# A mixture-of-experts kernel: the wait for hl at the head of down, the next first tile in a register, a full-height last matmul in the shared down

## What was changed

The wait for hl moves from the third block of gate_up to the head of down, where it also covers the last tile. The end of one expert, which is the first tile of the next, stays in a register of TensorE over the turns of the loop. In the shared down the last low matmul takes all 128 rows of smh; GpSimd writes zeros into the upper half of that block of shdl, and TensorE waits for one count more before the shared expert.

```diff
+                    pool.wait_ge(sh_lo, len(shared_pieces))
+                    pool.memset(shdl[HALF:P, 5, :].bitcast(f32), 0.0).then_inc(sh_lo, 1)
+                    pool.wait_ge(sh_lo, len(shared_pieces) + 1)
...
-                                    last = nc.tensor.matmul(so_ps[i % 2][:], smh[0:HALF, f, t], shdl[0:HALF, f, :],
-                                                            start=False, stop=True)
+                                    last = nc.tensor.matmul(so_ps[i % 2][:], smh[:, f, t], shdl[:, f, :], start=False, stop=True)
...
-                    pe.wait_ge(sh_lo, len(shared_pieces))
+                    pe.wait_ge(sh_lo, len(shared_pieces) + 1)
...
                     def down(g, par, last_tile=False):
+
+                        pe.wait_ge(hl_ready, g + 1)
                         for n, (f0, fw) in enumerate(FC):
...
                         for k in range(KD):
-                            if k == 2 and not first:
-                                pe.wait_ge(hl_ready, g)
                             if k == 3:
...
-                    expert(1, 1, expert(0, 0, 0, True))
+                    first_tile = pe.alloc_register("first_tile")
+                    pe.reg_mov(first_tile, expert(1, 1, expert(0, 0, 0, True)))
                     with pe.Fori(1, E // 2) as i:
-                        g0 = pe.value_load(bnd[0:1, bass.ds(2 * i - 1, 1)], min_val=1, max_val=E * CT)
-                        expert(2 * i + 1, 1, expert(2 * i, 0, g0))
+                        pe.reg_mov(first_tile, expert(2 * i + 1, 1, expert(2 * i, 0, pe.snap(first_tile))))
                     last = last_tile(pe)
-                    pe.wait_ge(hl_ready, last + 1)
                     down(last, 1, True)
```

## The computation

```python
H = einsum('btd,od->bto', x, W) + s_b * einsum('btr,bor->bto', xa, B_b)   # 16 x 256 tokens, 512 wide
scores = softmax(H @ gate_w.T); topk_w, topk_idx = top_k(scores, 6)       # weights normalised to sum 1
eo = einsum('ecf,edf->ecd', silu(g) * u, w_down)    # g, u: 352 wide; rows of one expert together
y  = scatter-add of eo * weight to the tokens
out = x + y + (silu(H @ sh_gate.T) * (H @ sh_up.T)) @ sh_down.T           # shared expert, 704 wide
```

## The kernel as it stood

| | before |
|---|---|
| median of 3 runs (range) | 2249.05 us (2246.37 to 2249.66) |
| profiled execution: time, span | 2241.89 us, 2239.7 us |
| TensorE matmuls busy | 2145.6 us, 96% |
| VectorE, ScalarE, GpSimd busy | 1200.0, 926.8, 1061.3 us |
| granted TensorE clock | 0.99 |
| experts, from about 640 us: TensorE busy in 1400 to 1800 us | 386.64 of 400 us |

### Its profile

How to read it: one execution, slowest core, us unless ns; L and a number is a source line. 1 busy time by engine, 2 the same in 40 slices (tenths; PEclk the granted TensorE clock), 3 DMA queues, 4 the chain that set the end, 5 groups by cost and what they waited for, 6 DMA issues and landing times. The chain is left out here.

```text
span 2239.7 us, 51025 instructions
## 1 busy us (share of the span) xinstructions
PE 2145.6 (96%) x11667; PEld 1860.3 (83%) x11668; DVE 1200.0 (54%) x2321; ACT 926.8 (41%) x1924; POOL 1061.3 (47%) x1152
## 2 busy tenths in 40 slices
PE   7899999999989999999999999999999999999997
PEld 6787777777778888888888888888888888888886
DVE  6888432233345555556555555555555555555554
ACT  3334111121244444455444444444444444444443
POOL 5777770000034544554555544555554454555544
PEclk9999999999999999999999999999999999999998
DMA  6344221111356666656665656656666666665654
GB/s 233 116 139 134 61 81 56 56 56 66 135 156 154 175 150 173 152 151 193 155 154 151 178 140 152 177 152 153 164 174 156 184 164 155 168 177 149 179 130 70
DMA packets 122630, 320.26 MB, mean 143 GB/s; under 512 B 20529, under 2 KB 29489, under 8 KB 121394
## 3 DMA queue, kind: packets, MB, share of 16 engines
q0 software_dynamic: 57648, 123.18, 27.2%
q1 hardware_dynamic: 64962, 196.82, 26.5%
HBM read 234.80 MB, written 85.66 MB: 143 GB/s over the span
## 5 line engine op out<-in xcount | busy, mean ns | idle before, releaser
L933 POOL DMA_INDIRECT out_dram<-eo,idxd x224 | 495.3, 2211 | 567.6 <-DVE eo L1023 381.0
L1023 DVE TENSOR_SCALAR eo<-o_ps,wT 128x512 f32 (+1 forms) x223 | 167.5, 751 | 399.9 <-DMA out_dram<-eo,idxd 242.1
L111 PE MATMUL g_ps<-wh,xgh 128*128 128x352 f32 x892 | 326.9, 367 | 49.2 <-DVE hl L1046 29.3
L1029 DVE TENSOR_TENSOR wl<-w_raw,wh x512 | 351.6, 718 | 10.9 <-ACT wh L983 9.9
L983 ACT CAST wh<-w_raw x512 | 302.6, 644 | 58.6 <-issue 41.8
L917 POOL DMA_INDIRECT xs<-H_rows,idxc x225 | 227.6, 1012 | 199.3 <-POOL idxc L914 188.7
L987 ACT ACTIVATE gs<-g_ps 128x352 f32<-128x352 f32 x223 | 103.6, 465 | 473.9 <-PE u_ps L113 473.9
L113 PE MATMUL u_ps<-wh,xgl 128*128 128x352 f32 x892 | 288.3, 323 | 0.0
L113 PE MATMUL g_ps<-wh,xgl 128*128 128x352 f32 x892 | 288.3, 323 | 0.0
L112 PE MATMUL g_ps<-wl,xgh 128*128 128x352 f32 x892 | 288.3, 323 | 0.0
L112 PE MATMUL u_ps<-wl,xgh 128*128 128x352 f32 x892 | 288.2, 323 | 0.0
(11 more groups left out here) (205 smaller groups left out, 3991.7 us busy)
## 6 DMA issues: line engine op xcount, KB each, us to landing
w_raw<-wE_dram SPq DMA_DIRECT2D x256, 544.0 KB, 4.7
xraw<-xT_dram SPq DMA_DIRECT2D x16, 512.0 KB
H_rows<-H_s SPq DMA_DIRECT2D x16, 512.0 KB
H_cols<-HT_s SPq DMA_DIRECT2D x16, 512.0 KB, 3.9
wt_raw<-H_cols SPq DMA_DIRECT2D x8, 1024.0 KB
xraw<-xn_dram SPq DMA_DIRECT2D x32, 256.0 KB
out_dram<-xraw SPq DMA_DIRECT2D x32, 256.0 KB, 2.0
xs<-H_rows,idxc POOLq DMA_INDIRECT x225, 4.3
```

The source lines that it names most:

```text
L111: nc.tensor.matmul(out_, lh, rh, start=first, stop=False)
L933: pool.indirect_dma_start(out=out, out_offset=bass.IndirectOffsetOnAxis(ap=idxd[par][:], axis=0), in_=eo[:, par * D:(par + 1) * D], in_off ...
L1029: dve.tensor_tensor(wl16[:, q % (2 * NCH), :], raw16[:, q % (2 * NCH), :], wh16[:, q % (2 * NCH), :], ALU.subtract).then_inc(wl_ready, 1)
```

## On the chip

Faster: a run takes 4.8% less time than it did.

The kernel after took 2135.75 us (median of 4 runs, 2133.62 to 2136.13), the kernel before beside it 2247.71 us (2228.69 to 2249.66). The ratio is 0.9518, interval 0.9466 to 0.957: 4.8% faster. The profiled spans are 2239.7 and 2131.5 us, 108.2 us apart.

A forecast was written before the change was run, and what follows sets the result against it. The prediction took TensorE to bound the kernel from the first expert tile on; 73 (hl) + 12 (register) + 10 (shared down) = 95 us, so 2249 becomes about 2155 us, range 2138 to 2192.

The forecast's parts named there:

- the mechanism that the forecast gave, 73 us for it: gate_up waits for hl halfway though only down reads it; waiting at down removes nearly all of 73 us.
- That the stop could just move: VectorE's 2.07 us wait before eo sets the pace: level or about 2252 us; within 0.2% 0.03, slower 0.02.
- the loop's branch stays; I count about 12 us: Top of expert loop: one read from memory goes, the branch stays; about 12 of 22.3 us saved.
- the forecast was 10 us: Shared down's 64-row matmul: at full rows it follows its neighbours without the idle gap, saving about 10 us.

## Looking back

### Why the prediction was right, and where its sizes were off

**The main cause.** The kernel became faster mainly because TensorE no longer waits for hl, the low part of gate times up that VectorE makes, before it needs it. VectorE mostly finishes hl a little after the third block of gate_up would begin; TensorE stood 73.1 us behind it in 151 stops of at most 0.9 us, with nothing else to do. At down, about 2.3 us later, hl is always there but for the last tile. With this wait alone put back the kernel took 2218.05 us instead of 2135.75, and its weight loads stood 87.3 us behind hl. With the wait one block later (0.96 us) instead of at down, it took 2134.34 us: it is enough that the wait lies later than the longest stop. This is the mechanism that the forecast gave, 73 us for it.

**That the stop could just move.** The forecast weighed that VectorE's wait before eo, its weighting of an expert's output rows, which the profile put down to the DMA of the adds into the output, sets the pace, so that TensorE would stop at down instead. It does not. VectorE's idle time before eo stayed, 399.9 us before, in the row below, and 406.9 after, while a tile fell from 1589.8 / 222 = 7.16 us to 1495.0 / 222 = 6.73, which TensorE's own instructions fill, and down shows no stop but the last.

```profile
L1023 DVE TENSOR_SCALAR eo<-o_ps,wT 128x512 f32 (+1 forms) x223 | 167.5, 751 | 399.9 <-DMA out_dram<-eo,idxd 242.1
```

The traces also show what eo keeps step with. In nine tiles of ten it starts 0.7 to 1.4 us behind the recorded end of down's last matmul, before and after alike, whichever of three labels its wait has (the adds' DMA, down's o_ps, issue), and hl ends 2.0 to 2.7 us behind that same end, at most 2.9. In the timeline of the kernel after, where that matmul ends at 1394.04 us, the third block of gate_up begins 2.1 us behind it, the fourth 3.1 and the next down 4.4. So a wait at the third block meets most hl too early, and at the fourth none. A wait of VectorE, which has time to spare, cost something only through the place at which TensorE looked for its result. What makes up the 1.5 to 2.2 us between VectorE's instruction before and eo was not tried; VectorE's program reads two numbers from SBUF in that stretch.

**The register.** At the top of the expert loop the weight loads stood 22.3 us, 31 times, where TensorE read the first tile's number. The forecast took the read away but let a part of the stop stay with the turn of the loop: "the loop's branch stays; I count about 12 us". This is the step that was wrong in size, and no row stood behind the 12. All 22.3 us went. With the read put back and used, the kernel took 2156.51 us; with the read put back and its value used by nothing, 2157.13 us, with 31 stops of 0.71 us. So the read makes the whole stop at this place, and the turn of the loop alone shows none. The Trainium skill, "Advanced Engine Details and Errata", section "Sequencer Loop", says that other engine instructions can be read and queued while a control instruction runs. The traces show both sides: behind the 24 matmuls of a gate_up the read of each expert's end leaves no stop, while at the loop's top the weight loads come 0.71 us late behind the read. That the work queued before the read makes the difference is likely, but was not tried.

**The parts are not independent.** The forecast added 73 and 12 as if each could be had alone. With the wait for hl at its old place and the register in, hl cost 87.3 us in 174 stops, not 73.1 in 151. None of the 31 tiles that began late in the kernel before stopped for hl; with the register in, 19 of them do. The register is worth 5 to 8 us without the moved wait and 21 to 22 us with it. In the sum of both this does not matter, since the old trace had both stops side by side and each microsecond counted once.

**The shared down.** For the last low matmul at 128 rows instead of 64 the forecast was 10 us; the stretch from the first to the last of these matmuls became 11.6 us shorter, and with the 64-row matmul put back alone the kernel took 2145.68 us, 9.9 more than after. The Trainium skill, "TensorEngine Tiling (Array Packing)", section "Key Properties", says that changing the tiling mode drains the array; its section "Available Configurations" lists 64 rows as a mode of its own. The traces agree as far as they go, which is not to the mode itself: the 64-row weight load came 0.37 us late (11.7 us over 32), while the 96-row matmuls of the experts follow their 128-row neighbours without a gap, here in the kernel after.

```profile
L1082 PE MATMUL o_ps<-wh,hh 96*128 96x512 f32 x223 | 89.1, 400 | 0.0
L1087 PE MATMUL o_ps<-wh,hl 96*128 96x512 f32 x223 | 88.1, 395 | 0.0
L1083 PE MATMUL o_ps<-wl,hh 96*128 96x512 f32 x223 | 87.6, 393 | 0.0
```

**The sum.** The forecast's 73 + 12 + 10 = 95 us stood against 108.2 us between the profiled spans: 94.8 in the experts, 11.6 in the shared expert, 1.8 elsewhere. Ten of the missing 13 are the register's, 1.6 the shared down's. The median of 2135.75 us lies 2 us under the forecast range of 2138 to 2192; the ratio 0.9518 on the 2249.05 us that the forecast started from gives 2140.6 us. That start was itself high: most later runs of the kernel before lay between 2231 and 2242 us.

### What to carry to other kernels

Wait for an operand where it is first read, not earlier: on the engine that bounds the kernel even a stop of half a microsecond counts once per tile. Here it was enough to move the wait by slightly more than the longest stop. When two stops lie in one chain, a stop that goes lets the next one grow, so the value of a part is read with the others in place, by putting that part alone back. In these traces the idle time of the weight loads, rather than of the matmuls (73.1 against 29.3 us behind hl), tells what a stop costs: the experts' gain was 94.8 us against 95.4 us of such rows, and with one part put back their stretch grew by 88.1 us against 87.3 (the wait for hl) and by 21.8 against 21.2 (the read).

### What the runs showed of the hardware

- A read of one number from SBUF into a register of TensorE at the top of the expert loop made its weight loads 0.71 us late, even when nothing used the number (31 stops, 22.0 us). The 64 reads that stand behind the 24 matmuls of a gate_up left no stop.
- A 64-row float32 matmul of 512 columns between 128-row ones lasted 493 ns against 395, and its weight load came 0.37 us late; taking all 128 rows, half of them zeros, was cheaper by 11.6 us over 32.
- The kernel before ranged from 2228.69 to 2249.66 us over its runs and the kernel after from 2133.62 to 2136.13. Why was not tried; the stops for hl alone do not explain it, since the kernel with that wait put back ranged only from 2217.32 to 2221.76.
